# A gated cross-attention and ternary feed-forward layer: where the peaks of the projection weights are found, and which engine clips the rounded tiles

**Trace summary.** One profiled execution on the slowest core, in us unless ns is written; L12 is line 12 of the kernel. 1 busy time (PEld: TensorE's weight loads), 2 busy tenths in 40 slices (PEclk: granted clock), 3 DMA queues, 4 the chain that ended last, 5 costly groups with the idle time before them and its releaser, 6 DMA issues.

```text
span 539.3 us, 8282 instructions
## 1 busy us (share of the span) xinstructions
PE 451.1 (84%) x3034; PEld 281.4 (52%) x3034; DVE 367.7 (68%) x682; ACT 294.7 (55%) x693; POOL 113.0 (21%) x114
## 2 busy tenths in 40 slices
PE   0587989888969697898989998677688777999997
PEld 0375566565746464665556664344344444555554
DVE  2585985879799998531245579999679997565121
ACT  3454768676566676753778587775345443342000
POOL 1210111111456565410000265542000000000000
PEclk9978999999999998999999999989889999999999
DMA  8951487784197776694686188761000000010101
GB/s 208 269 218 40 169 281 254 263 326 153 54 353 235 262 227 201 194 359 158 220 325 236 41 297 283 232 194 47 0 1 0 1 1 17 30 47 32 46 32 46
DMA packets 25112, 85.63 MB, mean 159 GB/s; under 512 B 3025, under 2 KB 5073, under 8 KB 24945
## 3 DMA queue, kind: packets, MB, share of 16 engines
q1 hardware_dynamic: 25072, 85.11, 46.3%
HBM read 81.82 MB, written 3.28 MB: 158 GB/s over the span
## 4 chain that ended last, share of the span: by engine, by line
PE 44%; DVE 35%; ACT 8%; DMA 7%; issue 5%; POOL 1%; SPq 0%; ACTq 0%; DVEq 0%
PE bank L1064 15%; PE bank L1246 15%; DVE run L981 7%; PE bank L1094 4%; DVE bank L969 4%; DMA stage<-w 4%; DVE smax L863 3%; DMA region_c<-ctx_t 3%; DVE region_i L992 2%; DVE wm L690 2%; PE bank L1216 2%; PE bank L1144 2%; ACT region_q L550 2%; ACT region_i L518 1%; DVE region_w L791 1%
## 5 line engine op out<-in xcount | busy, mean ns | idle before, releaser
L1216 PE MATMUL bank<-region_q,region_w 128*128 128x400 bf16 x512 | 96.3, 344 | 24.6 <-ACT region_aw L617 20.7
L425 POOL TENSOR_SCALAR region_i<-stage,wtot 128x1024 int16<-128x1024 f32 x64 | 74.1, 1165 | 61.5 <-ACT region_w L506 38.9
L1216 PEld LDWEIGHTS bank<-region_q,region_w 128*128 128x128 fp8e4 x512 | 49.0, 100 | 69.6 <-ACT region_aw L617 31.5
L1064 PE MATMUL bank<-region_x,region_w 128*128 128x400 f16 x384 | 72.2, 342 | 14.8 <-ACT region_h L499 9.5
L1064 PE MATMUL bank<-region_aw 128*128 128x400 f16 x384 | 66.5, 333 | 3.2 <-DVE region_aw L845 3.2
L1064 PEld LDWEIGHTS bank<-region_x,region_w 128*128 128x128 f16 x384 | 37.4, 100 | 46.4 <-ACT region_h L499 13.1
L550 ACT ACTIVATE region_q<-bank,smax 100x100 f32<-100x100 f32 x128 | 42.4, 348 | 33.6 <-DVE smax L863 33.5
L617 ACT ACTIVATE region_aw<-bank 128x400 f32<-128x400 f32 x60 | 30.1, 504 | 47.3 <-DVE bank L969 46.4
L1064 PEld LDWEIGHTS bank<-region_aw 128*128 128x128 f16 x384 | 37.2, 98 | 30.1 <-issue 2.1
L447 POOL TENSOR_TENSOR region_q<-region_q,srcp 100x400 f32<-100x400 f32 x32 | 28.3, 884 | 116.0 <-DVE srcp L853 116.0
L518 ACT ACTIVATE region_i<-stage 128x1024 bf16<-128x1024 f32 x45 | 47.7, 1059 | 6.5 <-DMA stage<-w 4.8
(11 more groups left out here) (138 smaller groups left out, 671.7 us busy)
## 6 DMA issues: line engine op xcount, KB each, us to landing
stage<-w SPq DMA_DIRECT2D x120, 512.0 KB, 4.5
region_w<-wq SPq DMA_DIRECT2D x8, 512.0 KB, 4.5
region_w<-wout SPq DMA_DIRECT2D x8, 512.0 KB, 4.6
region_w<-x_tok SPq DMA_DIRECT2D x8, 400.0 KB
region_x<-x_t SPq DMA_DIRECT2D x4, 800.0 KB, 6.4
out_t<-region_i SPq DMA_DIRECT2D x16, 200.0 KB, 1.9
region_w<-wkv SPq DMA_DIRECT2D x8, 256.0 KB, 4.6
region_aw<-wv SPq DMA_DIRECT2D x1, 1024.0 KB, 21.8
```

The costliest lines, as they stand in the source:

```text
L425: nc.gpsimd.tensor_scalar(wint[:, t % NWI, :], stage_tile(n), wtot[:, p // 2, 2:3], 0.0, ALU.mult, ALU.add).then_inc(w_int, 1)
L1064: last = nc.tensor.matmul(out, wk[a], xk[b], start=(k == first and n == 0), stop=(k == final and n == 2))
L1216: last = nc.tensor.matmul(bank[q % 3][:, 0:HALF], w1_q[:, j, k, :], xq_T[:, k, half * HALF:(half + 1) * HALF], start=(k == 0), stop=(k == ...
```

**Starting point.**

| | us |
|---|---|
| median of 3 runs | 540.07 (537.94 to 541.05) |
| profiled execution, its own time | 541.26 |
| its span | 539.3 |
| TensorE matmul busy (PE) | 451.1 |
| VectorE busy (DVE) | 367.7 |
| ScalarE busy (ACT) | 294.7 |
| GpSimd busy (POOL) | 113.0 |

**Computes.**

```python
# x (8, 100, 1024), ctx (8, 722, 256); Wq, Wout (1024, 1024); Wkv (2048, 256); w1 (4096, 1024), w2 (1024, 4096)
def xattn(q, ctx, Wq, Wkv, Wout):                    # 16 heads of 64, causal: only 100 context rows matter
    qp = q @ Wq.T
    k, v = jnp.split(ctx @ Wkv.T, 2, axis=-1)
    scores = jnp.where(causal, einsum('bhqd,bhkd->bhqk', qh, kh) / 8, finfo.min)
    return merge_heads(softmax(scores) @ vh) @ Wout.T

def activation_quant(x):                             # per row, 8 bits
    scale = 127.0 / jnp.clip(jnp.max(jnp.abs(x), axis=-1, keepdims=True), EPS, None)
    return jnp.clip(jnp.round(x * scale), -128.0, 127.0) / scale

def weight_quant(w):                                 # per matrix, -1, 0 or 1
    scale = 1.0 / jnp.clip(jnp.mean(jnp.abs(w)), EPS, None)
    return jnp.clip(jnp.round(w * scale), -1.0, 1.0) / scale

def ffn(x, w1, w2):
    h = gelu(activation_quant(x) @ weight_quant(w1).T)
    return activation_quant(h) @ weight_quant(w2).T

x = x + tanh(g_xattn) * xattn(layernorm(x), ctx, Wq, Wkv, Wout)
x = x + tanh(g_ffn) * ffn(layernorm(x), w1, w2)
```

**Change tried.** A job's peak unit goes from the first place of slot s + 1 to the last. VectorE reads it and makes the scale in slot s + 2, no longer in s + 1. The diagonal has two places, by the job's number in order, and the V scale has two more of its own; its magnitudes are taken in slot 2, its unit leads slot 3, and its scale is made in slot 3 (before: 1, 2 and 2). Of the 32 tiles of w1, VectorE clips those whose number is a multiple of 3 (11 tiles, before the 16 even ones), ScalarE the others; for w2 the division is as before.

```diff
--- before.py
+++ after.py
@@ -115,7 +115,7 @@
         run4 = sb("run4", [P, HALF], F32)
         region_d = sb("region_d", [P, 2 * HALF], F32)
         diag = region_d[0:S, :].rearrange("p (r t) -> p r t", r=2)
-        peaks = region_d[:, 0:2 * P].rearrange("p (r m) -> p r m", r=2)
+        peaks = region_d[:, 0:4 * P].rearrange("p (r m) -> p r m", r=4)
         ident = sb("ident", [P, P], F32)
         ident_b = sb("ident_b", [P, P], BF16)
         ones = sb("ones", [P, P], F32)
@@ -192,9 +192,9 @@
         slot_units[MEAN_SLOT].append(SUM_W1)
         slot_units[4 * (KC - 1)] = slot_units.pop(4 * (KC - 1) - 2)
         slot_units[4 * (KC - 1) - 2] = slot_units.pop(4 * (KC - 1) - 3)
-        slot_units[2] = [MAX_V] + slot_units[2]
+        slot_units[3] = [MAX_V] + slot_units[3]
         for s, job in job_slot.items():
-            slot_units[s + 1] = [(job, "M", 0)] + slot_units.get(s + 1, [])
+            slot_units[s + 1] = slot_units.get(s + 1, []) + [(job, "M", 0)]
 
         part_of_q = {}
         for c in range(1, KC):
@@ -292,7 +292,7 @@
 
         def by_dve(t):
 
-            return t % 2 == 0 and not NTILE + NSTAGE <= t < NTILE + 24
+            return t % (3 if t < NTILE else 2) == 0 and not NTILE + NSTAGE <= t < NTILE + 24
 
         def quantised(e, t):
 
@@ -688,7 +688,7 @@
                 raw, _, arrived, value = job_data(job)
                 dve.wait_ge(arrived, value)
                 link(nc.vector.tensor_reduce(wm[:, job:job + 1], raw, AX.X, ALU.max, apply_absolute_value=True))
-                nc.vector.tensor_scalar(peaks[:, 0, :], ident[:], wm[:, job:job + 1], None, ALU.mult)\
+                nc.vector.tensor_scalar(peaks[:, AT[job] % 2, :], ident[:], wm[:, job:job + 1], None, ALU.mult)\
                     .then_inc(peaks_made, 1)
 
             def find_peak(unit, first, count):
@@ -730,7 +730,7 @@
                 link(nc.vector.tensor_reduce(wm[:, NJOB + 1:NJOB + 2], wv_all, AX.X, ALU.max,
                                              apply_absolute_value=True))
                 for r in range(2):
-                    last = nc.vector.tensor_scalar(peaks[:, r, :], ident[:], wm[:, NJOB + r:NJOB + r + 1], None,
+                    last = nc.vector.tensor_scalar(peaks[:, 2 + r, :], ident[:], wm[:, NJOB + r:NJOB + r + 1], None,
                                                    ALU.mult)
                 last.then_inc(peaks_made, 1)
 
@@ -872,13 +872,13 @@
                 for c, kind, half in slot_units.get(s, []):
                     if kind == "V":
                         copy_v(c, half)
-                if s == 2:
+                if s == 3:
                     attn_scale()
-                if s - 1 in job_slot:
-                    scale(job_slot[s - 1])
+                if s - 2 in job_slot:
+                    scale(job_slot[s - 2])
                 if s in job_slot:
                     largest(job_slot[s])
-                if s == 1:
+                if s == 2:
                     v_magnitudes()
                 if s - 3 in job_slot:
                     split_lo(job_slot[s - 3])
@@ -1081,7 +1081,9 @@
                 elif kind == "M":
                     pe.wait_ge(peaks_made, COPIED[c, kind, half])
                     count = 2 if c == NJOB else 1
-                    last = nc.tensor.matmul(bank[u % 3][:, 0:count * P], ones[:], region_d[:, 0:count * P],
+                    first = 2 if c == NJOB else AT[c] % 2
+                    last = nc.tensor.matmul(bank[u % 3][:, 0:count * P], ones[:],
+                                            region_d[:, first * P:(first + count) * P],
                                             start=True, stop=True)
                 elif kind == "K":
                     for k in range(LC):
```

**After the run.** The kernel now needs 2.1% more time.

The kernel became slower: 551.6 us (549.83 to 554.35, 4 runs) against 540.56 us (537.94 to 542.89, 4 runs), a ratio of 1.0211, 95% interval 1.0157 to 1.0266. The span of the profiled execution is 547.8 us, 8.5 us more than before.

A forecast was written before the change was run, and what follows sets the result against it. The prediction took VectorE to bound the rounding of the first feed-forward matrix: 3.4 us from clips plus 1.5 us from the reordering make 4.9 us off 540.07, so 535.2 us, range 530.5 to 540.5.

The forecast's parts named there:

- VectorE bounds the rounding: While w1 is rounded in the attention slots, VectorE (busy 60.26 of 64 us) sets the pace; five fewer clips save 3.4 us.
- ScalarE has room for the five tiles: During w1's rounding, five more tiles add 5.4 us to ScalarE, which stood idle 19.1 us there waiting for VectorE's negation.
- removes TensorE's waits for the diagonal that it reads and for a bank with an unread peak: In the attention slots, the peak unit placed last wins 1.5 us of TensorE's 6.5 us of waits (2.9 and 3.6).
- The wait for the V peak: The V peak stays first in its slot, so its 1.1 us wait only moves and nothing is gained.
- The strongest way to the other side: ScalarE's signs delay projected-key copies, the later scale its split: 5.4 - 3.4 = 2 us net loss, 542.1 us; slower overall 0.11.

**Why the prediction was wrong.**

**Main cause.** The change took work from VectorE and short waits from TensorE, but made longer the one path that ends TensorE's stop in each pair of heads (the attention's period of four slots), and TensorE's clock fell behind that stop. TensorE stands after the K projections until ScalarE has copied the first key half. The longest such stop went from 2.9 to 6.4 us, the sum of these waits from 9.5 to 21.5 us, and TensorE then ran at a granted clock of 0.50. A pair of heads took 29.8 us during the rounding of w1 instead of 26.6, which makes 6.4 us in two pairs, of the 8.8 us by which the profiled execution was behind at the end of the attention. With TensorE kept busy through the stop by matmuls that nobody needs, the clock stayed at 1.00 there and the two pairs lost 2.2 us instead of 6.4 in the profiled executions: about two thirds of their loss was the clock, one third the longer path. The whole change then cost a ratio of 1.0107 instead of 1.0211, so about half of all the loss came back. What was left is not the longer path alone, as TensorE also ran at half the clock in places that this filler did not reach. Ahead of the two pairs the change lost 2.0 us, in part by the later scale of the V weights, whose wait went from 1.1 to 2.4 us, and behind them 1.7 us, on 21 matmuls at half the clock (5.39 us instead of 3.71).

**The forecast was 535.2 us, 4.9 us less; it came to 551.6.** Point by point:

- *VectorE bounds the rounding, so the five tiles of w1 that it no longer clips are won in full (3.4 us).* This step failed. VectorE was busy 94% of that stretch (146 to 210 us), but the way round a pair of heads also ran through ScalarE and TensorE, and that way became the longest. VectorE then waited: its busy time fell from 60.26 to 50.50 of 64 us, and the kernel was slower. Most of that fall, 7.6 us, was not clips but VectorE's negations of the row maxima, which took 16.7 us before and 9.1 after. The saving in clips hardly appeared in the stretch: 13 took 8.6 us before, 8 took 8.3 us after, since one of the eight took 3.52 us and the others 0.68 each.
- *ScalarE has room for the five tiles that it turns into -1, 0 or 1 in VectorE's place (signs), as it stands idle 19.1 us.* The room was there, but not at the place. In the slots that hold the key copies (16, 20 and 24) two signs instead of one stood between exponentials and copy: from row maxima to the first matmul that waited, 5.83 us instead of 4.89. With the key copies put ahead of both signs, the whole change cost 1.0052 instead of 1.0211.
- *The peak unit (the matmul that spreads the largest magnitudes of a weight block) placed last removes TensorE's waits for the diagonal that it reads and for a bank with an unread peak.* Right: 2.9 and 3.6 us went to nothing. But reading the peak a slot later put the making of one scale in each pair of heads, 1.28 us, between V copy and row maxima on VectorE, 4.70 us instead of 3.42. This cost was not in the sum at all: the prediction took the reordering to remove no arithmetic, which is so, and did not ask where the arithmetic would now stand. The order alone cost a ratio of 1.0106. The wait for the V peak was to move only, at 1.1 us; it became 2.4 us.
- *The strongest way to the other side: the signs delay the key copies, 542.1 us.* The mechanism was right and too small. It counted the signs (5.4 us, less the 3.4 us of clips), named the later scale only as holding up ScalarE's split of the weights, not as lying on the same path, and left out the clock.
- *The clock* was not in the prediction. In the kernel before it was 1.00 from 55 to 210 us, with the same stop at 2.88 us; it fell only behind slot 24, to 0.77 from 212 to 218 us. In one pair of heads after the change, what followed the stop took 0.99 us longer in its six matmuls (2.18 against 1.19 us), 0.33 in the transposes, 0.69 in the products with V and 0.64 in the rest of the query projection, 2.6 us in all.

The sum for one pair of heads, from the traces: scale 1.28, second sign 0.94, clock 2.6, together 4.8 us; 3.2 were lost (29.8 - 26.6). That the short waits that went gave back the other 1.6 us is a guess from this difference; no run shows it. The Trainium skill, page "TensorE: Matmul & The Clock Gate", section "What's actually happening", has the default state throttled and activity releasing it, with two levels; the traces agree, with 0.50 in the stretch behind the stop and 1.00 where the stop was filled.

**The parts together.** Alone, the new division of the clips cost 1.0074 and, with the stop filled, 0.9979 (0.9951 to 1.0006): the filler took all of its loss away, so its loss was the clock, unless the filler would speed up the kernel before as well. The order alone cost 1.0106 and, with the stop filled, 1.0031 (1.0000 to 1.0062), an interval that just meets the one without the filler (1.0058 to 1.0155). Filled and together they cost 1.0107, with 27.7 us for a pair of heads against 27.1 with the clips alone and 26.2 with the order alone (the last two in executions that were the fastest of ten). That this is so because scale and second sign stand on the same path fits the traces, but no run shows it by itself. Whether the filler would also speed up the kernel as it was before is open; it was not run. That kernel's granted clock fell behind slot 24 by itself, and with the filler and the new clips the third pair of heads took 20.0 us, before the change 22.25, so the clock's share of the loss may be smaller than the filled runs say.

**What to carry to other kernels.**

Before taking work from the busiest engine, follow the loop of one period through all engines, and ask what stands on it in program order: an engine's busy share does not say that its work is what the next stop waits for, and idle time of another engine does not lie where the work will be put. When work is put a slot later, look at what it now stands in front of, not only at what it no longer blocks. Several short waits of TensorE can cost less than one long one, since the matmuls behind the long one may run at half the clock: look at the granted clock behind each stop, as a stop's length does not settle it, and try filling the stop to price it, in the kernel before as well.

**What the runs showed of the hardware.**

- TensorE's granted clock fell to half behind stops of 3.8, 5.0 and 6.4 us in these traces, and stayed at 1.00 behind filled ones. Behind shorter stops it went either way, and the length did not tell which. Ahead of six matmuls of the query projection it was full behind 2.88 us in the kernel before and 3.33 us in the kernel after, and half behind 3.35 us with the order alone; behind a wait of 1.9 us ahead of the same 21 matmuls it was full in the kernel before and half for part of them in the kernel after. Six matmuls of 128x400 in f16 took 2.18 us at half the clock instead of 1.19. With the clips alone, ten runs of one kernel lay between 540.0 and 548.0 us at mean clocks of 0.962 to 0.973.
- Matmuls with constants into a bank that is overwritten later kept the clock up (1.00 from 146 to 210 us) for nothing but TensorE's own time: 30 of them took 5.24 us inside a stop that was there anyway.
- A VectorE operation on 4 values per partition can take long beside GpSimd. In the kernel after, timeline of 178 us, GpSimd's multiplication by the reciprocal sums, VectorE's negation and GpSimd's rounding of a tile:

```profile
177.63 0.85 POOL L447 TENSOR_TENSOR region_q<-region_q,srcp 100x400 f32<-100x400 f32 x1 [3.38 <-DVE srcp L853]
178.04 1.56 DVE L863 TENSOR_SCALAR smax<-smax 100x4 f32<-100x4 f32 x1
178.46 1.12 POOL L425 TENSOR_SCALAR region_i<-stage,wtot 128x1024 int16<-128x1024 f32 x1
```

The negation starts at 178.04, while GpSimd multiplies (until 178.48), and ends at 179.60, with the tile that GpSimd took next (179.58); the shortest one of this kernel took 0.17 us. It stands on the path to the key copies, 1.57 us in each pair of heads, before and after the change. The Trainium skill, page "SBUF — State Buffer", section "SBUF: two separate sides", calls the port pair that VectorE and GpSimd share an exclusive lock, held for a whole instruction; the two ends at the same time agree with it.
